# A selection done tile by tile, the row bounce moved to the sync queue, the first norm on VectorE, and new turns

### Which function is being tuned?

```python
# layer 0: keep the 128 channels of 256 with the largest key, per sample
score = mean(x over 64 rows)                     # (sample, channel)
key = r ** (1.0 / score)                         # r = u = cond_1024
sel = key >= sort(key)[C - 128]
alpha = sum(score) / sum(where(sel, score, 0))
x = x * ((sel & (u < 0.9)) * alpha)
# layer 1: attention of 16 heads, with a norm modulated by cond before and after
h = gamma(cond) * layer_norm(x) + beta(cond)     # gamma, beta: products with Wg, Wb
q, k, v = h @ Wqkv.T + bqkv
h1 = softmax(q @ k.T) / 16 @ v @ Wp.T + bp + x
x = gamma * layer_norm(h1) + beta + h1
# layer 2: linear attention (softmax of q over 16, of k over the rows), norm with
#          scale and shift from silu(cond), silu, out_W, gate by cond, added to x
# layer 3: graph attention in two directions over the first 20 rows, with the int32
#          adjacency (64 x 64 x 11 per sample), relu, added to x
```

### Which lines change?

- The selection is part of each tile's own stream: every step works on one tile (two samples) in the tile's own bank Y, and the masks no longer wait for the pair. The small VectorE operations of the selection are thus issued four times on 4 columns in place of twice on 8.
- TensorE gets a stream "h" of 8 turns with 4 bfloat16 products each (128 x 256, from the identity matrix into a bank); nothing reads their result.
- The rows bounced over DRAM (gamma and beta of layer 1) go on the sync queue, before rowvec and the later weights; the query row's bounce goes before the last weights. They were on ScalarE's queue and at the end of the sync queue.
- The first normalization of each tile is one VectorE operation, (x - mean) * rstd, in place of GpSimd's -mean*rstd and a ScalarE activation.
- The maximum of the energies of layer 1 is one reduction over both banks in place of two.
- The turns of all four engines are new.

```diff
+WARM = 8
...
@@ -39,28 +40,26 @@
 
 
 ORDER = {
-    "act": "piipdi1iaa13a203d1120331122333030c11232202102c03032c2031233312c22i0130313i1i2103022003111302i100213302123202111320312100000",
-    "pool": "ii12i30aa23a0133312212123332000231102130301i20i32132201011030120",
-    "pe": "pqppqqappqpqq1a2a130a13012313232020331133031123212212002300332022310233123102310201321303103203103123012123201201212130230100120331011220000",
-    "dve": "apqppqpqpqaaq12a30131211333022230010323122301323223030131223023113021230012031101302100212100031212030",
+    "act": "iipiiipaa1ai32311302c233133002213212100201i303i23203313212cc202c01313301123020203121131020103012013121220122313000300",
+    "pool": "ii1i320a01a2333a3222i1133120302012311i02301031201001332122002130",
+    "pe": "0h1230213ah12hh103hh1032haah1032a13123302132023303310322132121020121300332032032132112302012303013123010323213103121230120101012102020132210221013300300",
+    "dve": "a023102131a1230a12013a323021032131330222310003213221303132032023213211303230121231200101310321000120120021213030",
 }
 
 
 STEPS = {
-    "select_products": "p_score p_keyt0 p_keyt1 p_cnt p_sums",
-    "select_vectors": "p_rec p_mul p_key p_gt0 p_gt1 p_sel p_stat p_alpha p_mask",
-    "products": """p_mrow l1_zt l1_k l1_v l1_q l1_e l1_pt0 l1_pt1 l1_av0 l1_av1 l1_ot l1_wp
+    "products": """p_score p_keyt p_cnt p_sums p_mrow l1_zt l1_k l1_v l1_q l1_e l1_pt0 l1_pt1 l1_av0 l1_av1 l1_ot l1_wp
         l2_zt l2_k l2_v l2_ekt l2_eqt l2_ctx l2_y l2_yt l2_o
         l3_xt l3_sfp l3_st l3_k l3_q0 l3_q1 l3_aff l3_v l3_pt0 l3_pt1 l3_av0 l3_av1""",
-    "moved": """n1_z l1_h l1_qt l1_vbd l1_p0 l1_p1 l1_pts0 l1_pts1 l1_ots
+    "moved": """l1_h l1_qt l1_vbd l1_p0 l1_p1 l1_pts0 l1_pts1 l1_ots
         n2_z l2_xn l2_ke l2_ek l2_qe l2_eq n2b_z l2_h l2_e0 l2_e1
         l3_xts l3_sft l3_qt l3_vbd l3_p0 l3_p1 l3_pts0 l3_pts1""",
-    "vectors": """l1_x n1_st n1_mv l1_kbd l1_max0 l1_max1 l1_sub0 l1_sub1 l1_rec l1_o
+    "vectors": """p_rec p_mul p_key p_gt p_sel p_stat p_alpha p_mask l1_x n1_st n1_mv n1_z l1_kbd l1_max l1_sub0 l1_sub1 l1_rec l1_o
         l1_h1 n1b_st n1b_mv l1_a l1_x2 n2_st n2_mv
         l2_kmax l2_kb l2_qv l2_qmax l2_ksum l2_krec l2_qsum l2_qrec l2_ctxs
         l2_yr n2b_st n2b_mv l2_hv l2_s0 l2_s1 l2_og l2_x3
         l3_nz l3_sf l3_cn l3_tm l3_kbd l3_z0 l3_max0 l3_z1 l3_max1 l3_rec l3_o l3_r l3_fin""",
-    "sums": "n1_rs n1_nm l1_xb l1_hb n1b_rs n2_rs n2_nm l2_xb l2_qsub l2_kw n2b_rs n2b_nm l3_qn l3_qb l3_sfb l3_sub0 l3_sub1 l3_add",
+    "sums": "n1_rs l1_xb l1_hb n1b_rs n2_rs n2_nm l2_xb l2_qsub l2_kw n2b_rs n2b_nm l3_qn l3_qb l3_sfb l3_sub0 l3_sub1 l3_add",
...
-        stat = sb("stat", [P, NT // 2, KC, 2, 2 * TB])
-        score = [stat[:, g, :, 1, :] for g in range(NT // 2)]
+        stat = sb("stat", [P, NT, KC, 2, TB])
+        score = [stat[:, n, :, 1, :] for n in tiles]
...
+            sp.wait_ge(s["p_turned"], 1)
+            sp.dma_start(kept[:, 0:2], side_rows[0:B, 0:2]).then_inc(s["p_kept"], 16)
+            sp.dma_start(mask_bd[:], a["mask_bd"]).then_inc(s["ld_mask"], 16)
+            sp.wait_ge(s["p_kept"], 16)
+            spread(sp.dma_start, 0, 2, "p_rows")
             sp.dma_start(rowvec[:], a["rowvec"].rearrange("(o n) -> o n", o=1).to_broadcast([P, len(ROWVECS) * C + 1])
                          ).then_inc(s["ld_row"], 16)
             sp.dma_start(w[:, slice(*WEIGHT_LOADS[1])], a["w"][:, slice(*WEIGHT_LOADS[1])]).then_inc(s["ld_w1"], 16)
             for h in range(2):
                 sp.dma_start(cond_row[64 * h:64 * h + 64],
                              a["cond"].rearrange("(t h) c -> h t c", h=2)[h:h + 1].to_broadcast([64, NT, C])).then_inc(s["ld_cond"], 16)
+            sp.wait_ge(s["p_qrow"], 1)
+            sp.dma_start(kept[:, 2:3], side_rows[0:B, 2:3]).then_inc(s["p_kept_q"], 16)
             sp.dma_start(label[:], a["label"]).then_inc(s["ld_label"], 16)
             sp.dma_start(adj[:], a["adj"]).then_inc(s["ld_adj"], 16)
-            sp.dma_start(w[:, slice(*WEIGHT_LOADS[2])], a["w"][:, slice(*WEIGHT_LOADS[2])]).then_inc(s["ld_w2"], 16)
-            sp.wait_ge(s["p_qrow"], 1)
-            sp.dma_start(kept[:, 2:3], side_rows[0:B, 2:3]).then_inc(s["p_kept_q"], 16)
             sp.wait_ge(s["p_kept_q"], 16)
             spread(sp.dma_start, 2, 3, "p_rows_q")
+            sp.dma_start(w[:, slice(*WEIGHT_LOADS[2])], a["w"][:, slice(*WEIGHT_LOADS[2])]).then_inc(s["ld_w2"], 16)
             o = out.rearrange("(n p) c -> n p c", p=P)
             for n in tiles:
...
                 norm_scale("n1")
-                norm_shift("n1")
                 yield
...
-            act.dma_start(mask_bd[:], a["mask_bd"]).then_inc(s["ld_mask"], 16)
...
-            def rows_out():
-
-                yield
-                act.wait_ge(s["p_turned"], 1)
-                act.dma_start(kept[:, 0:2], side_rows[0:B, 0:2]).then_inc(s["p_kept"], 16)
-                yield
-                act.wait_ge(s["p_kept"], 16)
-                spread(act.dma_start, 0, 2, "p_rows")
-
             def cast():
...
-                normalize(x1[n][:], "n1")
...
+            def warm():
+
+                for _ in range(WARM):
+                    yield
+                    pe.wait_ge(s["ld_ident"], 16)
+                    for _ in range(4):
+                        pe.matmul(bank_x[1][:, 0:2 * P], ident[:].bitcast(BF16)[:, 0:P], ident[:].bitcast(BF16), start=True, stop=True)
 
             def tile(n):
                 X, Y = bank_x[n], bank_y[n]
                 yield
-                pe.wait_ge(*done("p_mask", n // 2))
+                pe.wait_ge(s["ld_small"], 16)
+                pe.wait_ge(s["ld_x", n], 16)
+                for k in range(KC):
+                    i = pe.matmul(Y[:, TB * k:TB * k + TB], x[n][:, k * P:(k + 1) * P], mean_of, start=True, stop=True)
+                i.then_inc(s["p_score", n], 1)
+                yield
+                pe.wait_ge(s["ld_ident"], 16)
+                pe.wait_ge(*done("p_key", n))
+                for b in range(TB):
+                    for k in range(KC):
+                        at = TB * n + b
+                        i = pe.transpose(Y[:, b * C + k * P:b * C + (k + 1) * P], lkey[:, k, at:at + 1].to_broadcast([P, P]), ident[:])
+                i.then_inc(s["p_keyt", n], 1)
+                yield
+                pe.wait_ge(s["ones_set"], 1)
+                pe.wait_ge(*done("p_gt", n))
+                for b in range(TB):
+                    for mh in range(KC):
+                        for k in range(KC):
+                            at = mh * TB + b
+                            i = pe.matmul(Y[:, at:at + 1], greater[n][:, k, b, mh * P:(mh + 1) * P], ones_b[:],
+                                          start=(k == 0), stop=(k == KC - 1))
+                i.then_inc(s["p_cnt", n], 1)
+                yield
+                pe.wait_ge(s["ld_const"], 16)
+                pe.wait_ge(*done("p_stat", n))
+                for k in range(KC):
+                    i = pe.matmul(Y[:, SUMS:SUMS + 2 * TB], ones[:], stat[:, n, k].rearrange("p q b -> p (q b)"),
+                                  start=(k == 0), stop=(k == KC - 1))
+                i.then_inc(s["p_sums", n], 1)
+
+                yield
+                pe.wait_ge(*done("p_mask", n))
                 for m, sample in ((P, 1), (S, 0)):
...
+                def normalize(src, name):
+
+                    dve.wait_ge(*done(name + "_rs", n))
+                    dve.tensor_scalar(z[n][:], src, mv[n][:, 0:1], rstd[n][:], ALU.subtract, ALU.mult).then_inc(s[name + "_z", n], 1)
 
                 def by_sample(dst, gain, bias):
 
@@ -920,11 +881,41 @@
                                               ALU.mult, ALU.add)
                     return i
 
+                by_half = Y[:, 0:KC * TB].rearrange("p (k b) -> p k b", k=KC)
+                bs = slice(TB * n, TB * n + TB)
+                yield
+                dve.wait_ge(*done("p_score", n))
+                dve.reciprocal(lkey[:, :, bs], by_half).then_inc(s["p_rec", n], 1)
+                dve.tensor_copy(score[n], by_half)
+                dve.wait_ge(s["p_ln"], 1)
+                dve.wait_ge(*done("p_rec", n))
+                dve.tensor_tensor(lkey[:, :, bs], lkey[:, :, bs], lnr[:, :, bs], ALU.mult).then_inc(s["p_mul", n], 1)
+                dve.wait_ge(*done("p_mul", n))
+                dve.tensor_scalar(lkey[:, :, bs], lkey[:, :, bs], LOG_MIN, LOG_MAX, ALU.max, ALU.min).then_inc(s["p_key", n], 1)
+                yield
+                dve.wait_ge(*done("p_key", n))
+                dve.wait_ge(*done("p_keyt", n))
+                dve.tensor_tensor(greater[n], bc(Y.rearrange("p (b c) -> p b c", b=TB), 1, KC), bc(lkey[:, :, bs], 3, C),
+                                  ALU.is_lt).then_inc(s["p_gt", n], 1)
+                yield
+                dve.wait_ge(*done("p_cnt", n))
+                dve.scalar_tensor_tensor(sel[:, :, bs], by_half, KEEP - 0.5, rng[:, :, bs], ALU.is_lt, ALU.mult).then_inc(s["p_sel", n], 1)
```

(28 more changed lines are left out.)

### Where does the old version spend its time?

One profiled execution on the slowest core, in us unless ns is written; L12 is line 12 of the kernel. 1 busy time (PEld: TensorE's weight loads), 2 busy tenths in 40 slices (PEclk: granted clock), 3 DMA queues, 4 the chain that ended last, 5 costly groups with the idle time before them and its releaser, 6 DMA issues.

```text
span 134.9 us, 3317 instructions; the slowest of 8 cores (133.1 to 134.9 us)
## 1 busy us (share of the span) xinstructions
PE 113.3 (84%) x1284; PEld 94.1 (70%) x1284; DVE 91.8 (68%) x252; ACT 75.4 (56%) x195; POOL 49.0 (36%) x91
## 2 busy tenths in 40 slices
PE   0579769979999999869896989999999999989600
PEld 0568444867888788748664858798899978978500
DVE  0218696945899499897999788978435843347970
ACT  0910013489484997557768975169219184968300
POOL 1100005399000014737749265824700376015420
PEclk9999965899999999999999999999999999999985
DMA  6799999999966400000000000000000000000004
GB/s 118 162 325 295 277 342 241 222 256 211 209 177 165 91 0 5 0 0 0 2 0 5 0 2 0 0 5 0 0 5 2 0 0 5 0 5 5 0 0 155
DMA packets 4673, 11.09 MB, mean 82 GB/s; under 512 B 692, under 2 KB 3132, under 8 KB 4164
## 3 DMA queue, kind: packets, MB, share of 16 engines
q1 hardware_dynamic: 3378, 9.37, 27.0%
q10 hardware_dynamic: 1280, 1.51, 4.7%
HBM read 10.33 MB, written 0.55 MB: 81 GB/s over the span
## 4 chain that ended last, share of the span: by engine, by line
PE 46%; DVE 25%; ACT 9%; issue 6%; DMA 5%; POOL 5%; ACTq 1%; DVEq 0%; POOLq 0%
PE bank L562 14%; DMA x<-in_x 5%; PE bank L570 4%; DVE stats L911 3%; ACT prob L533 3%; PE bank L693 3%; ACT z L451 3%; PE bank L576 3%; PE bank L637 3%; POOL rstd L322 3%; PE bank L768 2%; PE bank L792 2%; PE bank L681 2%; PE bank L803 2%; DVE q1t L1056 2%
## 5 line engine op out<-in xcount | busy, mean ns | idle before, releaser
L322 POOL TENSOR_TENSOR rstd<-mv,neg_half 128x1 f32<-128x1 f32 x16 | 8.9, 560 | 29.0 <-DVE mv L913 29.0
L562 PE MATMUL bank<-orow,w 128*128 128x40 f32 (+1 forms) x128 | 15.7, 281 | 0.0
L562 PEld LDWEIGHTS bank<-orow,w 128*128 128x128 f32 x128 | 14.8, 192 | 0.8 <-issue 0.6
L562 PE MATMUL bank<-ht,w 128*128 128x128 f32 x96 | 13.1, 283 | 0.9 <-ACT ht L490 0.8
L406 ACT ACTIVATE vbd<-neg_half 128x544 f32<-128x544 f32 (+1 forms) x8 | 6.9, 870 | 12.1 <-DVE side_rows L851 12.1
L451 ACT ACTIVATE z<-x,nmean,rstd 128x256 f32<-128x256 f32 x12 | 7.1, 602 | 11.6 <-POOL nmean L327 11.6
L562 PEld LDWEIGHTS bank<-ht,w 128*128 128x128 f32 x96 | 11.5, 191 | 2.7 <-issue 2.5
L570 PE MATMUL bank<-w,ht 128*128 128x256 f32 x48 | 12.0, 387 | 0.3 <-ACT ht L522 0.3
L374 POOL TENSOR_TENSOR prob<-prob,max 128x320 f32<-128x320 f32 x8 | 5.8, 726 | 15.3 <-DVE max L1045 15.3
L570 PEld LDWEIGHTS bank<-w,ht 128*128 128x128 f32 x48 | 8.5, 190 | 1.7 <-issue 0.9
L339 POOL TENSOR_TENSOR x<-h,sample_rows 128x256 f32<-128x256 f32 x4 | 2.9, 726 | 17.6 <-DVE h L953 17.6
(11 more groups left out here) (155 smaller groups left out, 296.2 us busy)
## 6 DMA issues: line engine op xcount, KB each, us to landing
w<-in_w SPq DMA_DIRECT2D x2, 1024.0 KB, 14.4
w<-in_w SPq DMA_DIRECT2D x1, 1792.0 KB, 30.0
sample_rows<-kept ACTq DMA_DIRECT2D x2, 512.0 KB, 13.6
rowvec<-in_rowvec SPq DMA_DIRECT2D x1, 896.5 KB, 14.5
adj<-in_adj SPq DMA_DIRECT2D x1, 880.0 KB
first_w<-in_first_w SPq DMA_DIRECT2D x1, 768.0 KB, 13.6
first_w<-in_first_w SPq DMA_DIRECT2D x1, 512.0 KB, 7.5
cond_row<-in_cond SPq DMA_DIRECT2D x2, 256.0 KB, 18.5
```

Of the source, the lines that this page charges most:

```text
L322: pool.tensor_tensor(rstd[n][:], mv[n][:, 1:2], neg_half[:], ALU.pow).then_inc(s[name + "_rs", n], 1)
L562: i = pe.matmul(dst[:, mh * n:(mh + 1) * n], W(name, k, mh * P, mh * P + P), rhs(k), start=(k == 0), stop=(k == KC - 1))
```

### What were the times without the change?

| | before |
|---|---|
| median of the timed runs | 137.46 us |
| profiled execution, its own time | 136.74 us |
| its span, slowest core (7) | 134.9 us |
| spans of the cores | 133.1 to 134.9 us |
| mean granted TensorE clock of core 7 | 0.959 |
| PE busy | 113.3 us (84%) |
| VectorE (DVE) busy | 91.8 us (68%) |
| ScalarE (ACT) busy | 75.4 us (56%) |
| GpSimd (POOL) busy | 49.0 us (36%) |
| chain that ended last | PE 46%, DVE 25%, ACT 9%, issue 6%, DMA 5%, POOL 5% |

### What was predicted before the run?

TensorE was taken to bound the kernel from about 30 us, the selection chain through TensorE and VectorE before. Head 0.7 + 0.3 + 1.2 - 1 = 1.2 us, plus 0.8 us later: 137.46 - 2.0 = 135.5 us, range 132.8 to 138.2.

### What happened to the run time?

Change in run time: +1.6%.

The changed kernel takes 139.7 us in the median (139.47 us the lowest), against 137.49 us for the kernel before in the same series: ratio 1.0157, 95% interval 1.0133 to 1.0181. The forecast was 135.5 us. One of the four runs took 149.95 us, with the cores of one die at a mean granted clock of 0.83 to 0.86; the ratio leaves it out, the median counts it.

What follows compares the result with a forecast made beforehand.

Steps and rivals of the forecast that it cites:

- the waits on the sync queue: Sync queue: the waits delay rowvec and later weights, which are first wanted far behind 30 us; no loss was put on this.
- The way to slower that was named: Head: clock still falls, VectorE full up to 30 us, layer 1's keys 1.5 us late, 139.0 us; chance of slower 0.23.
- the first mask rows: Selection in the head: read as turned at 20.28 us, behind the second pair's mask; new turns put tile 1's first.
- Tile 1's masked x: Selection in the head: expected about 0.7 us sooner, with tile 1's mask rows turned ahead of the other masks.
- The first norm: Each tile's first normalization, in the head: leaving the way over GpSimd and ScalarE was put at 0.3 us net gain.
- The 32 unread products: TensorE, 18 to 24 us: if they keep the clock up, 1 to 1.5 us saved; 1.2 us in the sum.
- The sum for all the rest: Terms besides the products: masked x 0.7, first norm 0.3, VectorE's loss 1, later turns and ScalarE's relief 0.8 us.
- the later turns: Behind the head: better turns and ScalarE's relief together were put at 0.8 us gained.
- the 1 us charged for VectorE's added operations: VectorE in the head: added small operations (3.1 us) and four normalizations (about 1.6 us), partly hidden, put at 1 us lost.

### Why was the prediction wrong?

The prediction was a gain of 2.0 us, to 135.5 us; measured was a loss of 2.2 us, to 139.7 us.

**The step that failed.** It was said that the waits on the sync queue only delay rowvec and later weights, first wanted far behind 30 us, and so cost nothing. The load that mattered was the int32 adjacency. It is used in layer 3, but ScalarE casts it much earlier, wherever its fixed order of turns says so, and the new order says so at about 37 us, ahead of a copy that layer 1's energies wait for. What should have been compared is not when a load's data is used but when the first instruction that waits for it comes up on its engine. The two halves of this stood in the diff: the wait in front of the adjacency's request, and the letter c, at place 34 of ScalarE's order before and at place 21 after. Of rowvec the step was wrong as well: GpSimd first used it at 28.1 us before the change, and after it waited 2.1 us for rowvec and 5.6 us for cond_row. But these waits cost nothing that shows: with the new queue alone put into the kernel before, they were 4.9 and 5.6 us, and the time stayed the same.

**The main cause of the outcome.** The adjacency lands at 42.87 us, ScalarE waits 5.5 us for it, and TensorE idles 5.7 us behind ScalarE in a stretch where it was full before (9.27 busy us of 15.00 from 30 us, against 15.00); on the eight cores this wait of TensorE is 4.2 to 5.8 us. Then the granted clock of TensorE, 1.00 ahead of the idle time, stands at 0.50, the lower level, until about 49 us (0.50 from 44 to 48 us, 0.67 from 48 to 50 us on core 4). The Trainium skill, "TensorE: Matmul & The Clock Gate", section "What's actually happening", says that a clock gate passes half of TensorE's pulses after the engine has been idle; this trace agrees, with 0.50 behind a hole of 5.7 us. At 0.50, 16 products of the energies take 1.99 us, and 1.02 us at 1.00. So from 44.3 to some 49 us half of the stretch is lost, by estimate another 2.4 us.

With the cast's turn moved by 12 places and nothing else, the kernel took 132.5 us; with the adjacency requested ahead of the wait and the turns untouched, 132.8 us. Either edit takes away some 7 us, against 5.7 + 2.4 = 8.1 us by the trace; where the 1 us between them went was not followed. The new queue alone, put into the kernel before, took 137.3 us, ratio 0.9989. So the loss is a collision of two parts of the change: the late load is needed for it and harmless without the early cast. The Trainium skill, "PSUM — Partial Sum Buffer", section "Engine vs sequencer instructions", says that ScalarE's queue is strictly first in, first out; here a ready copy stood 5.5 us behind a cast that waited. The rival, that the fuller head with its 32 unread products costs the time, is ruled out by the same two edits, which leave the head's work as it is; taking out the products alone gave 138.8 us, 0.9 us less.

**The way to slower that was named** (the clock still falls, VectorE full, layer 1's keys 1.5 us late, 139.0 us) came near the time by coincidence, as neither the clock's fall nor the late keys occurred. The clock between 18 and 24 us rose from 0.50 to 1.00, and the first product of layer 1's keys ran at 24.26 us against 25.55 us. This stretch was a gain, not the loss.

**The head (all that stands ahead of layer 1), term by term.** One reading was wrong: the first mask rows, tile 1's, were turned at 17.89 us before the change and not at 20.28 us, which were tile 2's. What held tile 1 was VectorE, whose fixed order had tile 1's masked x behind the second pair's mask. The first three lines are from the kernel before, the last from the changed kernel (start us, us, engine):

```profile
17.89 1.06 PE L666 MATMUL bank<-ident,mask_t 128*128 128x128 f32 x4
...
20.06 0.17 DVE L904 TENSOR_TENSOR mask_t<-sel,alpha 128x8 f32<-128x8 f32 x1
20.15 0.41 DVE L925 TENSOR_TENSOR x<-x,bank 128x256 f32<-128x256 f32 x1
...
19.17 0.41 DVE L914 TENSOR_TENSOR x<-x,bank 128x256 f32<-128x256 f32 x1
```

Tile 1's masked x was forecast 0.7 us sooner and came 1.0 us sooner (19.17 against 20.15 us). The first norm on VectorE takes 387 ns, against 595 ns on ScalarE and 0.26 us on GpSimd; its result stood at 21.7 us against 22.9 us, 1.2 us sooner, so the norm itself gave 0.2 us of the 0.3 us forecast. The 32 unread products were put at 1.2 us through the clock, and that term was too small: with the wait removed by the later cast, the kernel took 0.9625 of the kernel before with them and 0.9819 without, 2.7 us, give or take some 1.1 us (2.0 us by the medians). The sum for all the rest, +0.7 +0.3 -1.0 +0.8 = 0.8 us, was too small as well: a ratio of 0.9819 (0.976 to 0.9877) is a gain of 2.5 us of 137.5 us. Which part of that is the order of the masks, the first norm, the single maximum or the later turns was not tried; nor was the 1 us charged for VectorE's added operations, so that term stays open.

**Where the two sums meet.** Without the collision this change is worth 5.0 us (132.5 against 137.5 us), more than twice the forecast. The collision takes 7.2 us back, which leaves the loss of 2.2 us.

### What carries over to other kernels?

When a queue gets a wait in front of loads, list every load behind it and look for the first instruction on any engine that waits for it, in that engine's issue order: a conversion or a copy that prepares data for a much later stage can be the first. When an order is changed at the same time, do this with the new order and the late landing together, since here either alone was free. Put transfers that depend on nothing ahead of a wait on the same queue; in this kernel the sync queue issued nothing from 5.1 to 17.4 us, and the DMA engines, which had moved 304 to 324 GB/s from 8 to 14 us, moved 8 GB/s from 16 to 18 us.

### What did the runs show of the hardware?

TensorE's granted clock showed a third figure beside 1.00 and 0.50. With the cast moved to the later turn, from 34 to 42 us, cores 4 to 7 (one die) were granted 1.00 and cores 0 to 3 (the other) 0.93, 0.93, 0.82 and 0.82, TensorE being busy all 8.00 us on each; with the adjacency requested ahead of the wait cores 0 to 3 had 0.91, 0.91, 0.83 and 0.83. With the later cast and without the 32 products all eight were at 1.00 there. In steady 2 us windows of core 3 the figure is 0.81, and with the later cast one energy product takes 434 ns there in place of 376 ns on core 5. The kernel before with the new queue has it too, 0.81 on cores 0 to 3 from 42 to 44 us. The level came where TensorE was full, not behind an idle stretch, which sets it apart from the 0.50; but not every full stretch has it, as all eight cores of the kernel before were full and at 1.00 from 34 to 42 us.

The Trainium skill, "TensorE: Matmul & The Clock Gate", section "Seeing it yourself", tells of a limit on peak current that takes a whole die to 13/16 of the clock once three of its cores run dense products; 0.81 on one die and 1.00 on the other agree with that in these three kernels. One trace does not: in the changed kernel without the 32 products, cores 6 and 7 stood at 0.81 from 32 to 44 us while cores 4 and 5 of the same die stood at 1.00. What sets it off here was not found. Where it comes, part of what a fuller TensorE gains is taken back by a slower clock: by estimate 8 us at 0.82 are 8 x 0.18 = 1.4 us of work on those cores.
